# First logits stage: eight row buffers where there were four

### Which function is being tuned?

```python
W_k = ssp(edge_attr @ wk1_w + wk1_b) @ wk2_w + wk2_b
keys_j = W_k[:, None, :] * h_keys[col] @ wkl_w + wkl_b
queries_i = h_queries[row]
qk = jnp.sum(queries_i * keys_j, -1) / jnp.sqrt(jnp.float32(DK))
seg_max = jax.ops.segment_max(qk, row, num_segments=N)
ex = jnp.exp(qk - seg_max[row])
...
```

### What was edited?

The stage's row buffers, its load semaphores and the length of its unrolled loop body go from `U = 4` to `UR = 8`; with 58 groups the loops run 7 times and leave two groups over, where they ran 14 times and left two over. `U` stays as it is for other stages. The double buffers `oh`, `ohT`, `prod`, `dot`, `psQ` and the one `psT` are as before. In all other places of the stage `U` is replaced by `UR` in the same way.

```diff
-        rows = tmp("l0_rows", [P, U, GS, RS], F32)
+        UR = 8
+        rows = tmp("l0_rows", [P, UR, GS, RS], F32)
...
-        s_in = [sem(f"l0_in{u}") for u in range(U)]
+        s_in = [sem(f"l0_in{u}") for u in range(UR)]
...
-        n, rest = divmod(NT // GS, U)
+        n, rest = divmod(NT // GS, UR)
...
-                    sp.wait_ge(s_used, it * U + u + 1)
-                    sp.wait_ge(s_keys, it * U + u + 1)
+                    sp.wait_ge(s_used, it * UR + u + 1)
+                    sp.wait_ge(s_keys, it * UR + u + 1)
                     sp.dma_start(rows[:, u], ss[:, at(it, u), :]).then_inc(s_in[u], 16)
...
-                    pe.wait_ge(s_used, g1 + U - 2)
+                    pe.wait_ge(s_used, g1 + UR - 2)
...
-                    for u in range(U):
-                        queries(it, u, eight_blocks(nc, PE, E.blkS, it * U + u, E.NB), False)
+                    for u in range(UR):
+                        queries(it, u, eight_blocks(nc, PE, E.blkS, it * UR + u, E.NB), False)
...
-                act.sem_inc(s_keys, U)
+                act.sem_inc(s_keys, UR)
...
-                        onehots(it + (u + 2) // U, (u + 2) % U)
+                        onehots(it + (u + 2) // UR, (u + 2) % UR)
...
-                dve.sem_inc(s_used, U)
+                dve.sem_inc(s_used, UR)
```

More of the change, by code:

```diff
@@ L954, in phase_logits0 @@
         psQ = [pst(f"l0_psQ{k}", [P, GS, P]) for k in (0, 1)]
-        s_in = [sem(f"l0_in{u}") for u in range(U)]
+        s_in = [sem(f"l0_in{u}") for u in range(UR)]
         s_used, s_keys, s_oh, s_T, s_ohT, s_q, s_link = (
             sem("l0_" + k) for k in ("used", "keys", "oh", "T", "ohT", "q", "link"))
-        n, rest = divmod(NT // GS, U)
+        n, rest = divmod(NT // GS, UR)
         ss = E.ss.rearrange("p (t f) -> p t f", f=RS)
         def at(it, u):
-            return bass.ds(it * (U * GS) + u * GS, GS)
+            return bass.ds(it * (UR * GS) + u * GS, GS)
         with nc.Block() as block:
@@ L987, in queries @@
                 def queries(it, u, blocks, final):
-                    par, g1 = u % 2, it * U + u + 1
+                    par, g1 = u % 2, it * UR + u + 1
                     if not final:
@@ L1006, in _ @@
                 with pe.Fori(0, n) as it:
-                    for u in range(U):
-                        queries(it, u, eight_blocks(nc, PE, E.blkS, it * U + u, E.NB), False)
+                    for u in range(UR):
+                        queries(it, u, eight_blocks(nc, PE, E.blkS, it * UR + u, E.NB), False)
                 for u in range(rest):
-                    queries(n, u, eight_blocks(nc, PE, E.blkS, n * U + u, E.NB), u == rest - 1)
+                    queries(n, u, eight_blocks(nc, PE, E.blkS, n * UR + u, E.NB), u == rest - 1)
             @block.scalar
@@ L1055, in _ @@
                 with dve.Fori(0, n) as it:
-                    link.loop(0, it, 2 * U)
-                    for u in range(U):
+                    link.loop(0, it, 2 * UR)
+                    for u in range(UR):
                         logits(it, u, True)
-                    assert link.n == 2 * U, link.n
-                link.loop(0, n, 2 * U)
+                    assert link.n == 2 * UR, link.n
+                link.loop(0, n, 2 * UR)
                 for u in range(rest):
```

### What did one profiled run look like?

One profiled execution on the slowest core, in us unless ns is written; L12 is line 12 of the kernel. 1 busy time (PEld: TensorE's weight loads), 2 busy tenths in 40 slices (PEclk: granted clock), 3 DMA queues, 4 the chain that ended last, 5 costly groups with the idle time before them and its releaser, 6 DMA issues. The chain is left out here.

```text
span 3029.3 us, 47141 instructions
## 1 busy us (share of the span) xinstructions
PE 1972.5 (65%) x12965; PEld 1360.3 (45%) x12966; DVE 1669.8 (55%) x3692; ACT 552.9 (18%) x1243; POOL 1310.7 (43%) x1330
## 2 busy tenths in 40 slices
PE   7757666665277777773774566440817456988998
PEld 3344344343144444442664555330716445865444
DVE  5667666666366666664886664334534666663000
ACT  4603323322011111111331002000000000012221
POOL 2107777777177777774000000577777760000000
PEclk9975555555577666665555885555555555569999
DMA  9961111111333333332551660562424351210000
GB/s 146 269 172 42 40 38 40 39 38 31 139 101 98 102 100 101 99 101 73 159 161 43 212 210 1 137 170 64 114 67 105 88 94 53 66 31 1 0 0 11
DMA packets 143000, 269.20 MB, mean 89 GB/s; under 512 B 50539, under 2 KB 57459, under 8 KB 142692
## 3 DMA queue, kind: packets, MB, share of 16 engines
q1 hardware_dynamic: 82276, 156.17, 18.5%
q0 software_dynamic: 50944, 90.02, 12.9%
q10 hardware_dynamic: 9728, 22.39, 2.0%
HBM read 176.44 MB, written 93.60 MB: 89 GB/s over the span
## 5 line engine op out<-in xcount | busy, mean ns | idle before, releaser
L1633 POOL DMA_INDIRECT y_g<-table,srcI x440 | 433.8, 986 | 236.9 <-issue 133.6
L920 POOL DMA_INDIRECT by_src<-payS,RS_row x440 | 435.4, 990 | 204.2 <-issue 137.1
L2656 POOL DMA_INDIRECT by_dst<-payD,RD_row x416 | 403.2, 969 | 192.1 <-issue 129.2
L1760 PE MATMUL y_ps<-rows,y_val 128*128 x1248 | 285.7, 420 | 61.8 <-DVE y_val L1893 60.9
L1760 PEld LDWEIGHTS y_ps<-rows,y_val 128*128 128x128 f32 x1248 | 272.0, 330 | 96.8 <-issue 96.8
L846 PE MATMUL psKV<-scratch,ohDT 128*128 x1320 | 180.9, 281 | 79.0 <-DVE payS L894 79.0
L1893 DVE SCALAR_TENSOR_TENSOR y_val<-y_nodes,keyD,y_lg 128x128 f32 x624 | 171.0, 347 | 108.6 <-issue 108.6
L846 PEld LDWEIGHTS psKV<-scratch,ohDT 128*128 128x128 bf16 x1320 | 135.8, 104 | 140.8 <-issue 105.5
L2081 PE MATMUL d_ps<-d_feat,w1T 128*128 x448 | 184.4, 558 | 5.9 <-ACT d_feat L2126 5.9
L1381 POOL MEMSET scratch<- 1x3200 f32 x1 | 2.8, 2757 | 400.2 <-POOLq L1228 400.2
L208 PE MATMUL RS_psP<-RS_ohlo,RS_ohhi 128*128 128x512 f16 x448 | 97.1, 387 | 82.2 <-DVE RS_ohlo L195 82.2
(11 more groups left out here) (569 smaller groups left out, 4095.9 us busy)
## 6 DMA issues: line engine op xcount, KB each, us to landing
by_src<-unset POOLq DMA_DIRECT2D x8, 3770.0 KB
l_rows<-by_src SPq DMA_DIRECT2D x58, 520.0 KB
a_rows<-by_src SPq DMA_DIRECT2D x58, 520.0 KB, 4.5
rows<-by_dst_h SPq DMA_DIRECT2D x78, 292.0 KB
by_dst_h<-y_g ACTq DMA_DIRECT2D x55, 292.0 KB, 2.2
RS_line<-line_src SPq DMA_DIRECT2D x57, 256.0 KB, 3.3
lineD<-line_dst SPq DMA_DIRECT2D x57, 256.0 KB, 3.4
y_line<-line_dst SPq DMA_DIRECT2D x57, 256.0 KB
```

The source lines that it names most:

```text
L920: nc.gpsimd.indirect_dma_start(out=E.ss_rows, out_offset=bass.IndirectOffsetOnAxis(ap=R.row[:, par, j:j + 1], axis=0), in_=pay[:, par, j, ...
L1633: nc.gpsimd.indirect_dma_start(out=g[:, par, j, :], out_offset=None, in_=E.table1, in_offset=bass.IndirectOffsetOnAxis(ap=E.srcI[:, i * GS ...
L1760: nc.tensor.matmul(psA[u][:, bass.ds(at[WIN + j], 1), 0:V], val[:, u, j], rows[:, u, bass.ds(at[j], 1), 0:V], start=False, stop=False)
L2656: nc.gpsimd.indirect_dma_start(out=E.sd_rows, out_offset=bass.IndirectOffsetOnAxis(ap=R.row[:, par, j:j + 1], axis=0), in_=pay[:, par, j, ...
```

### What were the times without the change?

| | |
|---|---|
| time, median of 3 | 3037.8 us (3036.13 to 3038.94) |
| profiled execution, its own time | 3031.06 us |
| its span | 3029.3 us |
| PE busy | 1972.5 us (65%) |
| DVE busy | 1669.8 us (55%) |
| POOL busy | 1310.7 us (43%) |
| ACT busy | 552.9 us (18%) |
| mean DMA rate over the span | 89 GB/s |

### Faster or slower?

The edit hardly moved the run time (-0.24%).

| | before | after |
|---|---|---|
| time, median | 3037.85 us (20 runs) | 3030.71 us (3027.35 to 3037.49, 20 runs) |
| ratio to before | | 0.9976, 95% interval 0.9970 to 0.9982 |
| profiled execution, its own time | 3031.06 us | 3030.7 us |
| its span | 3029.3 us | 3028.6 us |
| stage, from the start of the first one-hot to the start of the last addition to the logits | 196.1 us | 191.35 us |

The kernel became 7.1 us faster (5.5 to 9.1 us by the interval). The spans of the two profiled executions can't show that: single executions differ by more, and here the one of after came 3.2 us later to the stage. Inside the stage the difference is plain, 4.8 us.

The account below looks back on a forecast made before the run. Late rows, with TensorE close behind, were taken to bound the first logits stage; 5.3 us of late rows plus 3.2 us of turns sum to 8.5 us, giving 3029.5 us, 8 in 10 between 3016 and 3037.

Parts of the forecast that it names:

- 5.3 us of late rows: First logits stage: the transposes' 48.1 us of idle exceeds the 42.8 us floor; only 5.3 us is due to late rows.
- 3.2 us of loop turns: TensorE's loop in the first logits stage: seven turns fewer give 7 x 0.46 = 3.2 us more.
- 24.7 us of row waits: VectorE's waits for rows before one-hots inside the loop; expected to vanish, but not all to come back as time.
- the floor: TensorE's idle between groups while its sequencer loads eight block numbers: 42.8 us over the stage with 14 turns.
- the case that the forecast priced at 3013 us: If 0.65 us is no floor and VectorE sets the pace, the 24.7 us come back whole: 3013 us.
- The 0.65 us: TensorE's idle between groups with only "issue" named, taken for 42 gaps of the floor.
- The 1.11 us for a turn: TensorE's idle where its loop turns over, about 1.11 us, taken 14 times in the floor.
- the 0.46 us of the forecast: Saving for each TensorE loop turn dropped, 0.46 us, taken for seven turns.
- The risk that a longer body is fetched late: TensorE's doubled loop body is fetched late, every gap costs 1.11 us: 62.2 instead of 48.1 us, 3052 us; slower 0.08.

Follow-up runs that it names:

- fixed blocks and eight buffers: Whole change, but TensorE uses blocks 0 to 7 for every group instead of loaded numbers, against the kernel before: 3028.63 us against 3057.28 us, ratio 0.9907.
- fixed blocks and four buffers: Kernel before, with its four buffers and short loop bodies, but TensorE uses blocks 0 to 7 for every group: 3053.92 us, ratio 0.9986 to the kernel before.

### Why was the prediction right in the end and wrong in its parts?

The forecast was 3029.5 us, 8.3 us under the kernel before, from two terms: 5.3 us of late rows and 3.2 us of loop turns (8.5 us in sum, of which the forecast kept 8.3). Measured were 3030.71 us, 7.1 us under it. That it came so close is in part luck: the first term was too large, the second too small.

**The main cause.** Two limits lay close together: rows that came late, and TensorE, which with the rows on time sets the pace and idles between two groups while its sequencer takes eight block numbers into registers. The change lifts the rows and lengthens TensorE's loop body from four to eight groups, and the idle ahead of the transposes falls from 48.1 to 42.7 us. Neither part alone is worth much: the longer body with four buffers kept the time (ratio 0.9996, stage 197.4 us, where before takes 196.1 to 197.4 us), eight buffers with the old body took 0.1 to 1.5 us off the stage. Both together bring it to 191.3 us. That what the stage saves lands in the kernel's time was right too: with fixed blocks and eight buffers the stage was 27.1 to 28.4 us shorter and the kernel 28.7 us faster.

**That not all of the 24.7 us of row waits would come back: right.** The waits did vanish, down to 1.2 us, but VectorE now waits 18.3 us for TensorE's look-ups instead. Those 24.7 us had been slack for the most part, and the way to see it was that the transposes' idle never fell under a floor.

**That the floor comes from the block numbers: right; that it is their loading alone: not shown.** With fixed blocks and eight buffers the stage fell to 169.0 us and the kernel by 28.7 us (ratio 0.9907), VectorE busy 74.91 of 82 us. A gap that waits for no row fell from 0.74 to 0.19 us. But the second eight look-up matmuls of each group became shorter too, 36.6 us in the stage where they took 61.8 us. So the block numbers cost TensorE time in its look-ups as well, which the forecast did not see, and no run takes out the loads alone. VectorE setting the pace is the case that the forecast priced at 3013 us; it comes only when the block numbers go. With fixed blocks and four buffers the stage stayed at 194.6 us and the kernel fell by only 3.4 us, so the rows were a true limit too, just under TensorE's (196.0 us with eight buffers and the old body).

**The step that failed** is the sentence that put the floor with 14 turns at 42 x 0.65 + 14 x 1.11 = 42.8 us, "so only 5.3 us is due to late rows". The 0.65 us was the smallest gap seen, taken as the usual one. With eight buffers and 14 turns, where no row is late, the gaps are 0.74 to 0.79 us and 1.1 us at the turn, 47.2 us in sum. So the eight buffers alone were worth 48.1 - 47.2 = 0.9 us of gaps beside the first trace of before, and about 2.2 us (88.1 - 38.7 for the first two gaps = 49.4, less 47.2) beside a second trace of before, on the chip of the eight buffers, not 5.3 us. The 1.11 us for a turn, read where the trace named a late one-hot, held: with the rows on time the gap at the turn is 1.11 to 1.18 us.

**The term for the turns** was too small: 4.6 us (47.2 - 42.6) instead of 3.2 us. A turn costs only about 0.36 us over the gaps that follow it, less than the 0.46 us of the forecast, or some 2.5 us for seven turns. The other 2 us the forecast did not have: with eight buffers the gaps fall from 0.75 to about 0.66 us behind the fourth after a turn, which a body of four does not reach. The two errors partly cancel: in gaps 5.4 us were won instead of 8.5 us (6.7 us beside the second trace of before), in the stage 4.8 us beside the first trace and about 6 us beside the second. The measured 7.1 us has an interval from 5.5 to 9.1 us, so the stage can account for it; whether the 1 to 2 us between the middle values lie elsewhere, no trace shows, as the stretch behind the stage alone took between 1411.0 and 1416.7 us in the ten traces.

**The risk that a longer body is fetched late** did not come at eight groups (three instruction packets in the stage) but is real: at 28 groups 18 packets were fetched and TensorE idled 5.86 us at the turn, which took back what the shorter gaps had saved; with look-up matmuls that were 2.7 us longer in sum, the stage came to 195.7 us. The Trainium skill says in "Runtime: NRT & Kernel Launch", section "Instruction fetch mechanics", that a taken branch whose target is not in the window that is held has to wait for a DMA fetch; the trace of the 28-group body agrees, with 5.86 us of idle and 0.29 MB on the instruction queue.

### What carries over to other kernels?

A wait that ends last on one engine is not yet what the stage gains when it goes: look at the idle of the engine behind it, say which limit comes next, and take a floor read from the smallest gaps for a guess: here 0.65 us did not hold once the rows were on time, and a run with the buffers alone showed it. When a change of buffers also changes the length of an unrolled loop, split the two, since here the body's length gave most of the gain and only with the rows on time. Block numbers that a busy engine takes through registers for every group are work on the path like any other: here the stage took 191 us with them and 169 us with fixed ones.

### What did the runs show that was not expected?

The gaps between TensorE's groups depend on the place in the loop body: 0.74 to 0.78 us in the four gaps after a turn, 0.65 to 0.68 us in the later ones, with the same instructions in each and no other engine named. With 28 groups in the body most later gaps stay at 0.65 to 0.71 us. The place in the body is not all of it, as the kernel before, with a body of four, has gaps of 0.65 us too, some of them with "issue" as here. Why, the runs leave open.
